# A two-layer attention kernel: tokens in row order, a column-order copy of q for the width products, all of v ahead of them, 128 contraction rows, and the first pair's height rows by variant and through DRAM

### Which function is being tuned?

```python
def _L0_conv_ref(x, qkv_w, qkv_b, proj_w, proj_b, rel_pos_h, rel_pos_w):
    qkv = x.reshape(b, n, dim) @ qkv_w + qkv_b                    # n = 1024 tokens
    ...                                                           # q, k, v: [heads, n, 16]
    attn = jnp.einsum('bqc,bkc->bqk', q * SCALE, k)
    r_q = q.reshape(b * NUM_HEADS, h, w, HEAD_DIM)
    rel_h = jnp.einsum('bhwc,hkc->bhwk', r_q, Rh)
    rel_w = jnp.einsum('bhwc,wkc->bhwk', r_q, Rw)
    attn = attn + rel_h[:, :, :, :, None] + rel_w[:, :, :, None, :]
    attn = jax.nn.softmax(attn, axis=-1)
    out = jnp.einsum('bqk,bkc->bqc', attn, v)
    ...
    return out @ proj_w + proj_b

x = x + _L0_conv_ref(_gn(x), ...)
x = x + _L1_conv_ref(_gn(x), ...)     # _L1: qkv weights plus low-rank adapters
```

### What was edited?

Tokens lie in row order inside each half image. The h products read 16 neighbours at a time. For the w products GpSimd first writes a copy of q with rows and columns exchanged (`turn_q`, into the variant rows of q[0], which are free then; the first two of its six slots do not overlap the x parts that v still reads). All four units of v come ahead of the position products, and in the first layer the products that fold the bias of v (`fold`) come ahead of v. q_parts and the tables have 128 partitions instead of 96, the added ones zero (padded by ScalarE at the start). Of the first pair's h rows only variant 0 goes straight from SBUF, a row for each key row; variants 1 to 3 are read back from DRAM, which now holds all six pairs. The second store of h waits for the low parts of h, no longer for the first pair's w rows. High and low parts of h go in one DMA. Six small idle products stand ahead of the first scores. The adapters of the second layer move from pair 1 to pair 2.

```diff
 K_SPLITS = 2
 QK_SPLITS = Q_SPLITS + K_SPLITS
 
-CLOCK = ((22, 2, 4), (5, 2, 4))
+READY = 6
+CLOCK = ((22, 2, 4, READY), (5, 2, 4, READY))
...
+def h_loads(p, v):
+
+
+    return p // 2 + (1 if p % 2 or v else 0)
...
+        self.tables = sb("tables", [128, 1 + 2 * TABLE], F32R)
         self.eps = sb("eps", [CH, 1])
...
+        self.q_parts = sb("q_parts", [128, PAIRS, N], F32R)
         self.q = [sb(f"q{i}", [128, VARIANTS, 2, N], F32R) for i in range(2)]
...
+        self.q_turned = self.q[0][:, 1:VARIANTS].rearrange("p v e n -> p (v e) n")
...
 def place_first_h(eng, t, S, part):
 
 
-    rows = t.q[0][MAIN + KROWS * part:MAIN + KROWS * (part + 1)].rearrange("p v e n -> p (v e) n").bitcast(F32)
-    for b in range(2):
-        for g in range(COLBLOCKS):
-            eng.dma_start(rows[:, :, bass.ts(2 * g + b, GRID // 2)], t.h_parts[part][b::2, 0, bass.ts(g, GRID // 2)].bitcast(F32)
-                          ).then_inc(S.h_first, 16)
+    for e in range(2):
+        row = t.q[0][MAIN + KROWS * part:MAIN + KROWS * (part + 1), 0, e].rearrange("p (g b n) -> p g b n", g=COLBLOCKS, b=2)
+        for b in range(2):
+            lines = t.h_parts[part][2 * e + b::4 * VARIANTS, 0].rearrange("p (g n) -> p g n", g=COLBLOCKS)
+            eng.dma_start(row[:, :, b].bitcast(F32), lines.bitcast(F32)).then_inc(S.h_first, 16)
...
     def place_h(p, i):
-        for v in range(VARIANTS):
-            for part in range(2):
-                source = scratch["h"][part, :, p - 1].rearrange("(r v e) n -> v r e n", v=VARIANTS, e=2)[v]
-                sp.dma_start(t.q[i][MAIN + KROWS * part:MAIN + KROWS * (part + 1), v].bitcast(F32), source).then_inc(S.h_rows[i][v], 16)
+        for v in range(0 if p else 1, VARIANTS):
+            source = scratch["h"][:, p].rearrange("(k v e) n -> v k e n", v=VARIANTS, e=2)[v]
+            sp.dma_start(t.q[i][MAIN:128, v].bitcast(F32), source).then_inc(S.h_rows[i][v], 16)
...
     place_w(0, 0)
-    sp.wait_ge(S.rows[0], 16 * rows_loads(0))
+    sp.wait_ge(S.h_stored, 64)
+    place_h(0, 0)
     place_w(1, 1)
     sp.wait_ge(S.h_first, 16 * 8)
-    sp.wait_ge(S.h_stored, 64)
     place_h(1, 1)
 
...
 
+def turn_q(nc, pool, t, S):
+
+    for p in range(PAIRS):
+        pool.wait_ge(S.qk_lo, p + 1)
+        pool.wait_ge(S.q_again, PAIRS)
+        if p:
+            pool.wait_ge(S.q_turned, p)
+        if p == 2:
+            pool.wait_ge(S.v_done, V_UNITS)
+        src = t.q_parts[:, p, :].rearrange("p (g h w) -> p g w h", g=COLBLOCKS, w=KCOLS)
+        nc.gpsimd.tensor_copy(t.q_turned[:, p, :].rearrange("p (g w h) -> p g w h", g=COLBLOCKS, w=KCOLS), src.bitcast(F32)
+                              ).then_inc(S.q_turned, 1)
+
+
 def store_layer(nc, pool, t, S, scratch):
 
     for part in range(2):
-        if part == 0:
-            pool.wait_ge(S.rel_hi, TABLE_UNITS)
-        else:
-            pool.wait_ge(S.rows[0], 16 * rows_loads(0))
+        pool.wait_ge((S.rel_hi, S.rel_lo)[part], TABLE_UNITS)
         for b in range(2):
-            dst = scratch["h"][part].rearrange("k u (g b n) -> k (u g) b n", g=COLBLOCKS, b=2)[:, :, b]
-            src = t.h_parts[part][b::2, 1:PAIRS].rearrange("p u (g n) -> p (u g) n", g=COLBLOCKS)
+            dst = scratch["h"][64 * part:64 * (part + 1)].rearrange("k u (g b n) -> k (u g) b n", g=COLBLOCKS, b=2)[:, :, b]
+            src = t.h_parts[part][b::2].rearrange("p u (g n) -> p (u g) n", g=COLBLOCKS)
             pool.dma_start(dst, src.bitcast(F32)).then_inc(S.h_stored, 16)
 
...
 
     def value_unit(u):
         if u >= 2:
-            pe.wait_ge(S.rel_lo, REL_UNITS - len(REL_BANKS) + u - 1)
+            pe.wait_ge(S.v_taken, u - 1)
         for s in range(2):
             for m, (c, w_part, x_part) in enumerate(PRODUCTS):
                 last = nc.tensor.matmul(v_bank(t, u)[:, C * s:C * (s + 1)], (t.x_hi, t.x_lo)[x_part][:, c, bass.ts(2 * u + s, 128)],
                                         t.wv[:, w_part, c, :], start=(m == 0), stop=(m == len(PRODUCTS) - 1))
         last.then_inc(S.v_done, 1)
 
+    if "fold" in hooks:
+        hooks["fold"]()
     pe.wait_ge(W.wv_set, 2)
     value_unit(0)
-    value_unit(1)
-
-
-    grid = t.q_parts[:].rearrange("p u (g a b i l) -> p u g a b i l", g=COLBLOCKS, a=HBLOCKS, b=WBLOCKS, i=BLOCK)
+    if "fold" in hooks:
+        pe.wait_ge(G.bias_set, LAYERS)
+    for u in range(1, V_UNITS):
+        value_unit(u)
+
+
+    rows = t.q_parts[:].rearrange("p u (g h w) -> p u g h w", g=COLBLOCKS, w=KCOLS)
+    columns = t.q_turned.rearrange("p u (g w h) -> p u g w h", g=COLBLOCKS, w=KCOLS)
     pe.wait_ge(W.table_set, 1)
+    pe.wait_ge(G.padded, PAIRS)
     pe.wait_ge(S.qk_lo, Q_SPLITS)
     pe.wait_ge(S.q_again, Q_SPLITS)
     for u in range(REL_UNITS):
         if 2 <= u < 4:
             pe.wait_ge(S.qk_lo, Q_SPLITS + 1)
         elif 4 <= u < 6:
-            pe.wait_ge(S.v_taken, u - 3)
+            pe.wait_ge(S.v_taken, u - 1)
         elif u >= 6:
             pe.wait_ge(S.rel_lo, u - len(REL_BANKS) + 1)
         is_w, first = divmod(u, TABLE_UNITS)
+        if u == TABLE_UNITS:
+            pe.wait_ge(S.q_turned, PAIRS)
         bank = rel_bank(t, u)
         for i in range(LINES):
             for b in range(2):
                 if is_w:
                     line = KCOLS * b + LINES * first + i
-                    queries = grid[:, :, b, :, first, :, i]
+                    queries = columns[:, :, b, LINES * first + i, :]
                     dst = bank[:, bass.ts(i, LINE)]
                 else:
                     line = SIDE // 2 * b + LINES * first + i
-                    queries = grid[:, :, :, HBLOCKS // 2 * b + first, :, i, :].rearrange("p u g b l -> p (u g) b l")
-                    dst = bank.rearrange("p (a i l) -> p a i l", i=LINES, l=BLOCK)[:, :, i, :]
+                    queries = rows[:, :, :, line, :].rearrange("p u g w -> p (u g) w")
+                    dst = bank.rearrange("p (a i w) -> p a i w", i=LINES, w=KCOLS)[:, :, i, :]
                 last = nc.tensor.matmul(dst, table_window(t, is_w, line, b), queries,
                                         start=(i == 0 and b == 0), stop=(i == LINES - 1 and b == 1), skip_group_check=True)
         last.then_inc(S.rel_done, 1)
 
-    value_unit(2)
-    value_unit(3)
-    if "fold" in hooks:
-        pe.wait_ge(S.v_taken, V_UNITS)
-        hooks["fold"]()
+    pe.wait_ge(S.rel_lo, REL_UNITS - len(REL_BANKS) + 3)
+    keep_clock(clock[3])
 
...
                 pe.wait_ge(S.spread, (VARIANTS - 1) * p + s // COLBLOCKS)
-                if p:
-                    pe.wait_ge(S.h_rows[p % 2][s // COLBLOCKS], 16 * h_loads(p))
+                pe.wait_ge(S.h_rows[p % 2][s // COLBLOCKS], 16 * h_loads(p, s // COLBLOCKS))
             if m >= S_RING:
                 pe.wait_ge(S.exp_done, m - S_RING + 1)
...
-    for u in range(2):
+    for u in range(V_UNITS):
         take_v(u)
     for u in range(REL_UNITS):
         act.wait_ge(S.rel_done, u + 1)
         src, high, _ = rel_places(t, u)
         nc.scalar.activation(high, src, ACT.Copy).then_inc(S.rel_hi, 1)
     split(QK_SPLITS - 1)
-    for u in range(2, V_UNITS):
-        take_v(u)
 
     for n in range(STEPS):
...
     if is_w:
-        src = bank.rearrange("p (l a i) -> p a i l", l=LINES, i=BLOCK)
-        dsts = [part.rearrange("p u (a b n) -> p (u a) b n", a=HBLOCKS, b=WBLOCKS)[:, :, first].rearrange("p a (i l) -> p a i l", i=BLOCK)
-                for part in t.w_parts]
+        src = bank.rearrange("p (i a) -> p a i", i=LINES)
+        dsts = [part.rearrange("p u (h f i) -> p (u h) f i", h=SIDE, i=LINES)[:, :, first] for part in t.w_parts]
         return src, *dsts
     src = bank.rearrange("p (u n) -> p u n", u=PAIRS * COLBLOCKS)
-    dsts = [part.rearrange("p u (g a n) -> p (u g) a n", g=COLBLOCKS, a=HBLOCKS // 2)[:, :, first] for part in t.h_parts]
+    dsts = [part.rearrange("p u (g a n) -> p (u g) a n", g=COLBLOCKS, a=TABLE_UNITS)[:, :, first] for part in t.h_parts]
     return src, *dsts
 
...
+        if i == 2 and "fold" in hooks:
+            hooks["fold"]()
     for u in range(REL_UNITS):
...
-                dve.wait_ge(S.v_done, V_UNITS)
+                dve.wait_ge(S.rel_done, REL_UNITS)
             nc.vector.tensor_copy(t.q[p % 2][0:MAIN, v], t.q[p % 2][0:MAIN, 0].bitcast(F32)).then_inc(S.spread, 1)
 
...
-        if p == 0 and "fold" in hooks:
-            hooks["fold"]()
         normalise(p)
         if not exact:
             check_range(nc, t, G, layer, p)
...
+        act.wait_ge(G.idle_set, 1)
+        for p in range(PAIRS):
+            nc.scalar.activation(t.q_parts[QROWS:128, p, :], t.idle[QROWS:128, 0:1].broadcast_to((128 - QROWS, N)), ACT.Copy
+                                 ).then_inc(G.padded, 1)
         scalar_layer(nc, act, t, S[0], W[0], G, False, sums_used=S[1].stats_done)
         scalar_layer(nc, act, t, S[1], W[1], G, False)
...
-    scratch = {"h": dram("h", [2, 2 * SIDE, PAIRS - 1, N])}
+    scratch = {"h": dram("h", [2 * 2 * SIDE, PAIRS, N])}
```

(47 more changed lines are left out.)

### What does the profiler show before the change?

One profiled execution on the slowest core, in us unless ns is written; L12 is line 12 of the kernel. 1 busy time (PEld: TensorE's weight loads), 2 busy tenths in 40 slices (PEclk: granted clock), 3 DMA queues, 4 the chain that ended last, 5 costly groups with the idle time before them and its releaser, 6 DMA issues.

```text
span 328.7 us, 4260 instructions; the slowest of 8 cores (326.3 to 328.7 us)
## 1 busy us (share of the span) xinstructions
PE 305.5 (93%) x1607; PEld 162.6 (49%) x1607; DVE 156.4 (48%) x260; ACT 236.0 (72%) x273; POOL 41.3 (13%) x46
## 2 busy tenths in 40 slices
PE   8699999999999999999989895899999999999980
PEld 8579986433434443333267895443433344434220
DVE  3868634432491627360687762443525261723160
ACT  1367535999699999999247652599999999999810
POOL 7644103140210000000006110300000000000000
PEclk9878556999999999999999755699999999999997
DMA  7316876497494959400003677746778887820011
GB/s 177 75 36 108 213 114 142 145 178 131 68 119 86 125 92 129 67 0 0 0 3 65 104 209 101 164 126 99 101 113 103 112 110 104 112 51 0 2 48 56
DMA packets 14267, 31.10 MB, mean 95 GB/s; under 512 B 3320, under 2 KB 5176, under 8 KB 14240
## 3 DMA queue, kind: packets, MB, share of 16 engines
q1 hardware_dynamic: 12416, 24.68, 49.1%
q0 software_dynamic: 1712, 6.01, 5.7%
q10 hardware_dynamic: 112, 0.07, 0.1%
HBM read 7.94 MB, written 6.03 MB: 43 GB/s over the span
## 4 chain that ended last, share of the span: by engine, by line
PE 82%; DMA 4%; ACT 4%; DVE 4%; SPq 1%; issue 1%; POOL 1%; ACTq 0%; DVEq 0%
PE scores L608 33%; PE acc L619 29%; PE scores L596 5%; PE scores L635 4%; PE scores L554 4%; DMA q<-split 3%; PE acc L564 2%; PE acc L596 2%; ACT q_parts L735 2%; DMA x<-in_x 2%; ACT probs_ring L773 1%; PE scores L718 1%; PE acc L1016 1%; DVE q L865 1%; PE acc L345 1%
## 5 line engine op out<-in xcount | busy, mean ns | idle before, releaser
L773 ACT ACTIVATE probs_ring<-scores 128x1024 f32<-128x1024 f32 x192 | 185.9, 1022 | 30.5 <-PE scores L608 30.4
L608 PE MATMUL scores<-q,k 128*128 128x512 f32 x384 | 117.1, 429 | 5.4 <-DMA q<-split 5.0
L608 PEld LDWEIGHTS scores<-q,k 128*128 128x128 f32 x384 | 66.8, 193 | 92.2 <-issue 38.7
L619 PE MATMUL acc<-probs_ring,v 128*32 128x512 f32 x768 | 102.7, 607 | 1.3 <-ACT probs_ring L773 1.3
L893 DVE CAST q<-q 112x2048 fp32r<-112x2048 f32 x36 | 43.9, 1275 | 36.6 <-DMA q<-split 13.6
L898 DVE STREAM_TRANSPOSE turned<-acc 128x512 f32<-128x512 f32 x12 | 8.6, 716 | 87.1 <-PE acc L619 87.1
L619 PEld LDWEIGHTS acc<-probs_ring,v 128*32 128x32 f32 x768 | 15.1, 108 | 37.5 <-issue 32.3
L498 POOL CAST q_parts<-q_parts 32x1024 fp32r<-32x1024 f32 x12 | 12.4, 1034 | 91.8 <-ACT q_parts L735 91.0
L554 PE MATMUL scores<-q,split 96*128 96x512 f32 x72 | 20.7, 448 | 3.2 <-DVE split L372 2.4
L596 PE MATMUL scores<-q_parts,tables 96*128 96x192 f32 x96 | 21.0, 390 | 1.4 <-issue 0.9
L596 PEld LDWEIGHTS scores<-q_parts,tables 96*128 96x128 f32 x96 | 20.2, 308 | 1.7 <-issue 1.0
(11 more groups left out here) (84 smaller groups left out, 167.7 us busy)
## 6 DMA issues: line engine op xcount, KB each, us to landing
q<-split SPq DMA_DIRECT2D x24, 256.0 KB, 5.7
scratch_h<-q POOLq DMA_DIRECT2D x8, 640.0 KB, 7.0
q<-scratch_h SPq DMA_DIRECT2D x80, 64.0 KB
k<-late SPq DMA_DIRECT2D x36, 128.0 KB, 8.0
q<-q_parts SPq DMA_DIRECT2D x12, 256.0 KB, 7.0
q<-q_parts SPq DMA_DIRECT2D x12, 128.0 KB, 7.4
q<-q SPq DMA_DIRECT2D x16, 64.0 KB
x<-in_x SPq DMA_DIRECT2D x4, 192.0 KB, 4.5
```

The costliest lines, as they stand in the source:

```text
L608: last = nc.tensor.matmul(dst[:, half(n)], t.k[p % 2][:, e, bass.ts(KEY_TILES[s], 128)], t.q[p % 2][:, KEY_TILES[s] % VARIANTS, e, half(n) ...
L619: last = nc.tensor.matmul(t.acc[p % 2][VW * m:VW * (m + 1), :], t.v[:, p, KEY_TILES[s], HD * e:HD * e + VW], probs[:, e, half(n)], start=( ...
L773: nc.scalar.activation(t.probs[n % P_RING][:, e, :], score_buffer(t, m)[:], ACT.Exp, bias=-SHIFT).then_inc(S.exp_done, 1)
```

### What were the times without the change?

| what | value |
|---|---|
| median of 3 runs | 332.82 us (331.48 to 332.82) |
| the profiled execution's own time | 330.48 us |
| span of its slowest core | 328.7 us |
| TensorE products, busy | 305.5 us (93%) |
| ScalarE, busy | 236.0 us (72%) |
| VectorE, busy | 156.4 us (48%) |
| GpSimd, busy | 41.3 us (13%) |
| chain that ended last | PE 82%, DMA 4%, ACT 4%, DVE 4% |

### Did it help?

Slower: a run takes 3.8% more time than it did.

The changed kernel takes 344.48 us (median of 4, 343.76 to 345.39) against 332.15 us for the kernel before on the same chip: a ratio of 1.0377, with a 95% interval of 1.0341 to 1.0412. The profiled execution took 343.76 us, the span of its slowest core is 342.0 us.

The account below looks back on a forecast made before the run. Products and the w rows' transfer behind them were taken to set the start of each layer's scores; 3 us gained in the first layer and 4 in the second, against about 1 us for late copies, gave 327 us, between 320 and 337.

Parts of the forecast that it names:

- v ahead: All v products ahead of the position products in each layer: about 3 us at full clock, 5.1 us gone behind them.
- 3.3 us removed from the end: Bias products of v, behind the position products before the change: their 3.3 us were to be gone there.
- hide behind v and h: GpSimd's turned copies: at 1034 ns for 1024 elements, six cost 6.2 us and delay nothing.
- copies that come late: Turned copies of q not ready in time: about 1 us set against the gains of both layers.
- The other price: Turned copies at the rate of 384 elements read in pieces, 943 ns: 2.5 us for one, 15 us for six.
- The gain itself: Stage between q and the first scores: 3 us less in the first layer, 4 us in the second.
- the transfer of the first pair's w rows: Behind the products, ahead of the scores: about 6 us instead of 8.56, with less small traffic though stores run beside it.
- 11.4 us in the second layer before: From the last low part's end at 195.45 to 206.86 us, read as the w rows travelling.
- Part of the clock: Position products, at half clock (0.53) before: 128 rows and v ahead bring some back, 16 units about 9.6 us against 13.4.
- The other side: Slower kernel, chance 0.21: copies of 2.5 us or more, clock at half, scores some 3 us later each layer, 339 us.

### Why was the prediction wrong?

Forecast were 327 us, faster, between 320 and 337; measured were 344.48. **The main cause is that the w products start later, held by two things that the change put ahead of them: 16 small products behind which TensorE's clock fell on most cores, and GpSimd's turned copies of q (its copies with rows and columns exchanged).** With the small products put back behind the position products the kernel took 338.81 us; with the copies left out as well, 332.73 us, against 332.26 us for the kernel before in the same runs. Together the two account for 11.8 of the 12.3 us. Leaving out the copies alone brought only 2.2 us (342.3 us), since v stayed slow on most cores.

**v ahead was priced at 3 us at full clock, and the small products at nothing in their new place.** The first price was right where the clock held: all 48 products of v took 5.6 us, on three cores. Five of eight cores ran v at half clock, in up to 10.5 us. The granted clock fell from 1.00 to about 0.50 at the end of the 16 products of one column each that fold v's bias and that now stand ahead of v. Two kernels had them there, the changed one and the one without the copies, and on 12 of their 16 cores the clock fell between 0.5 us before the end of these products and 2.0 us behind it, and v took 8.8 to 10.6 us; five kernels had them behind, and on none of their 40 cores did v take more than 6.2 us. The forecast counted these products as 3.3 us removed from the end, and never asked what they do ahead of v. The Trainium skill ("TensorE: Matmul & The Clock Gate", Part 1: The HAM clock gate) says of the clock that "the default state is throttled, and activity releases the throttle"; the fall to about 0.50 behind products of one column fits that, though TensorE shows as busy throughout. That it is their single column that counts was not tried by itself.

**The turned copies were expected to hide behind v and h, and this is the term that was mis-sized in both layers.** The forecast took 1034 ns for one, from a copy that reads neighbours, 6.2 us for six, and put down about 1 us for copies that come late. They took 1951 ns each. In the second layer the six ran one behind the other from 193.1 to 205.7 us on the slowest core, 12.6 us, none waiting for v, and TensorE stood idle for 5.7 us between h and w products. The other price that the forecast named, 2.5 us, was too high. In the first layer the slow v adds to it: four of the six copies write where v's operands lie and wait for the last v product, which on the slowest core held them for 5.5 us, so that the last four ran from 38.68 to 46.93 us. On the three cores with v at full clock none waited. With the small products behind, leaving the copies out brought the mean start of the first layer's scores from 56.3 to 52.5 us, and took another 2.6 us from the way to the second layer's (158.7 to 156.1 us). The Trainium skill ("GPSIMD Engine Reference", Performance pitfalls for Q7 kernels) puts reads with an inner step of over 8 bytes at 2.9 cycles an element instead of 1.9, half as much again; the copies read with a step of 64 bytes, and the trace has 1951 against 1036 ns, a factor of 1.9. The measurement decides, and the direction agrees.

**The gain itself was not there.** Products that end earlier were to start the scores 3 to 4 us earlier in each layer. Without copies and with the small products behind, the position products were quick (all 64 in 9.0 us on the slowest core, against 13.4 before), and v and the small products no longer stood at the end, yet the first scores came at 52.5 us in the mean, against 51.4 before. In that state the scores wait for the transfer of the first pair's w rows, and where these were asked for earlier, it took longer. With all of the first pair's h rows sent straight from SBUF again, as before the change, the w rows were asked for at 43.2 us instead of 46.3, and the scores came at 51.2 us. With GpSimd's stores put behind the w rows as well, they were asked for at 41.8 us, and the scores came at 51.4: the transfer took 9.5 us on one core. The forecast had put it at 6 us from 8.56; it took 6.5 and 6.1 us in the changed kernel, where it came late, and 6.8 us in the second layer without copies and with the small products behind. Two things about SyncE's queue were missed. The forecast read 11.4 us in the second layer before as travel of the w rows; 2.9 us of that is SyncE's queue still issuing the first h rows and the w rows. And it knew that the stores would run beside them, but gave that no price: eight such issues took 5.3 us with no store in flight and 8.8 to 9.7 us beside four stores. Why the transfer takes longer the earlier it is asked for stays open.

**Part of the clock came back, as expected, but not by the 128 rows.** In the second layer the h products of the changed kernel ran at full clock, 16 in 1.95 us, against 3.40 us before. Without copies and with the small products behind, they did so with 96 rows too, and the time was 333.08 us against 332.73 with 128 rows. Whether v ahead or the row order keeps the clock up there was not tried by itself, nor were the six idle products and the moved adapters.

**The other side was seen, but too small.** It was put at 339 us, with a chance of 0.21, from copies of 2.5 us or more and a clock at half in the position products. The copies took less than that, and the clock fell earlier, in v.

### What carries over to other kernels?

Before a stage is made faster, ask what its followers wait for: here the scores waited for the w rows, and products that ended 3 us earlier gained nothing, since the transfer then took longer, while the two delays ahead of the w products together cost 11.8 us. Small products are not free by their own length; placed ahead of a long run they can leave it at half clock, and on eight cores the slowest one decides. Price a copy from one that reads with the same step. And a copy written into a buffer that others still read starts when they end, whatever idle time its engine has before.

### What did the runs show of the hardware?

- Cores of one launch take different clocks in the same program. In the changed kernel cores 0, 1 and 7 ran v at full clock (5.6 us), cores 2 and 6 wholly at half (10.5 us); the spans went from 334.3 to 342.0 us, where they had been 326.3 to 328.7 us.
- SyncE's DMA issues are longer while GpSimd's stores are in flight: eight issues of the first h rows took 5.3 us with no store in flight, 6.5 to 7.4 us beside two stores and 8.8 to 9.7 us beside four.
- Products that read q with a step of 16 elements are slower, but by little. In the kernel without copies and with the small products behind, at full clock, 16 products that read neighbours started 1.79 us ahead of the next group (112 ns each), and 8 with the step 1.32 us (165 ns each). In the changed kernel, at full clock (core 6, first layer), 8 w products on turned copies started 0.95 us ahead of the next group (119 ns each). So six turned copies of 1.95 us were made in each layer to save 32 x 46 to 53 ns, 1.5 to 1.7 us of products.

The five groups of the second layer without copies from which the 112 and 165 ns are read (timeline: start, length; 16 h products, 8 h, then 8 h and 8 w, 8 w, and 16 w):

```profile
187.77 1.95 PE L613 MATMUL scores<-q_parts,tables 128*128 128x192 f32 x16
189.56 1.05 PE L613 MATMUL acc<-q_parts,tables 128*128 128x192 f32 x8
190.46 2.39 PE L613 MATMUL scores<-q_parts,tables 128*128 128x192 f32 x16
192.67 1.50 PE L613 MATMUL acc<-q_parts,tables 128*128 128x192 f32 x8
193.99 2.84 PE L613 MATMUL scores<-q_parts,tables 128*128 128x192 f32 x16
```
